# Two 16-head attention phases: score matmuls over two 64-row strips instead of 128 zero-padded rows, causal mask added by matmul, two-bank reads

### What does this kernel compute?

```python
def _L0_attn_ref(x, Wq, Wk, Wv, Wo, bo):          # causal, 16 heads of 8
    q, k, v = split_heads(x @ Wq), split_heads(x @ Wk), split_heads(x @ Wv)
    scores = jnp.einsum('bhqd,bhkd->bhqk', q, k)
    scores = jnp.where(jnp.tril(jnp.ones((n, n), dtype=bool)), scores, -jnp.inf)
    attn = jax.nn.softmax(scores / np.sqrt(HD).astype(np.float32), axis=-1)
    ctx = jnp.einsum('bhqk,bhkd->bhqd', attn, v)
    return ctx.transpose(0, 2, 1, 3).reshape(b, n, D) @ Wo + bo

def _L0_ffn_ref(...):                             # 16 heads of 4 (K, V), no mask, then a mixture of experts
    scores = jnp.einsum('bhsk,bhtk->bhst', Q[..., :KPH], K) / math.sqrt(KPH)
    attn = jax.nn.softmax(scores, axis=-1)
    ao = jnp.einsum('bhst,bhtv->bhsv', attn, V)
    ...                                           # router, 8 experts, top 2
    return hs + 0.3 * moe_out

x = _layernorm(x + _L0_attn_ref(...)); x = _layernorm(x + _L0_ffn_ref(...))
x = _layernorm(x + _L1_attn_ref(...)); x = _layernorm(x + _L1_ffn_ref(...))
```

### What was edited?

- The keys are kept in two planes (`kp`) instead of four: plane 0 holds the even heads of a job, plane 1 the odd ones, so that each half of 64 rows holds one head and 32 zero rows. A score matmul contracts over 64 rows, and two heads (rows 0 to 63 and 64 to 127) are given to TensorE one after the other on different row strips, into different banks.
- `max` makes two heads in two banks, and VectorE reads both with one reduce_max. On the diagonal two bf16 matmuls (identity times mask) add the mask in PSUM, in place of the tensor_tensor_reduce.
- `score` is cut in units of two, one and one heads; the three score banks are used in turns of two, one, one, and ScalarE reads both banks of a pair at once. In `attn1` a unit spans two key chunks of 256 columns.
- Each plane of keys is written by one instruction of 1,024 columns (ScalarE plane 0, VectorE plane 1); the clearing of `kpad` by GpSimd and its 52 transfers are gone. Queries are made once per group of heads, by VectorE.
- The order of the steps is computed from assumed times per column of VectorE and ScalarE. In the first job of each phase, every `max` unit also issues two dummy matmuls (`keep_warm`) of 512 columns.

```diff
-        self.kpad = sb("kpad", [P, G, HG, S], F32R)
+        self.kp = sb("kp", [P, 2, G, S], F32R)
...
+        self.each = 1 if causal else BANK // qw
+        self.panels = [self.chunks[c:c + self.each] for c in range(0, len(self.chunks), self.each)]
+        self.units = [(p, j, heads) for p in range(len(self.panels)) for j, heads in ((0, 2), (1, 1), (3, 1))]
+        self.maxima = [(c, x, j) for x in self.halves for c in range(qw // P) for j in range(2)]
+    def first(self, p):
+        return max(0, P * self.panels[p][0] - self.q0) if self.causal else 0
+    def width(self, p):
+        return self.each * self.qw - self.first(p)
...
 def attention_steps(jobs, late):
...
     for n, job in enumerate(jobs):
...
+        if n >= 2:
+            vector = max(vector, ready[n - 2])
+        if job.g not in made:
+            made[job.g] = True
+            timed += [(vector - KEYS_AHEAD, ("keys", job.g, 0)), (vector - KEYS_AHEAD + 0.1, ("queries", job.g, 0))]
+        before = vector - 1.0
+        for i, (c, x, j) in enumerate(job.maxima):
+            timed.append((before, ("max", n, i)))
+            before, vector = vector, vector + 2 * job.keys(c, x) * VECTOR_NS + VECTOR_FIXED
+        timed.append((vector + 0.4, ("top", n, 0)))
+        ready.append(vector + 2.0)
...
+    scalar, lagging = 0.0, []
+    for n, job in enumerate(jobs):
+        if ready[n] > scalar + 2.0:
+            for panel in lagging:
+                weigh(scalar + 1.5, *panel)
+            lagging = []
+        scalar = max(scalar, ready[n])
+        before = scalar - 0.5
+        for i, (p, j, heads) in enumerate(job.units):
+            timed.append((before, ("score", n, i)))
+            if not j:
+                lagging.append((n, p))
+                if len(lagging) > LAG:
+                    weigh(before, *lagging.pop(0))
+            before, scalar = scalar, scalar + heads * job.width(p) * SCALAR_NS + SCALAR_FIXED
+    for panel in lagging:
+        weigh(scalar + 1.5, *panel)
     return [s for _, s in sorted(timed, key=lambda x: x[0])]
-MAX_FROM, MAX_TO, TOP_AT, KEYS_AT, RECIPROCAL_AT, INVERSE_AT = -0.3, 0.7, 0.8, 0.0, 0.1, 2.6
 LAG = 2
+VECTOR_NS, VECTOR_FIXED, SCALAR_NS, SCALAR_FIXED, KEYS_AHEAD = 1.04e-3, 0.15, 0.83e-3, 0.17, 4.0
 WORK_STEPS = ("max", "top", "keys", "queries", "inverse", "sums", "spread", "pack")
-WORK, TILES = 4, 3
...
+WORK = 2
+TURNS = (0, 1), (2,), (0,), (1, 2), (0,), (2,)
+RING, OUTPUTS = 4, 4
...
+    banks = Banks(ph, [K.psum[:, 2 * i:2 * i + 2, :] for i in range(WORK)])
+    o_ps = K.bank(7)
...
+    unit_banks, user = [], {}
+    for at in range(len(unit_no)):
+        taken = TURNS[at % len(TURNS)]
+        unit_banks.append((taken, max(user.get(b, -1) for b in taken)))
+        user.update(dict.fromkeys(taken, at))
...
+    def tile(at, w):
+        taken = unit_banks[at][0]
+        return K.psum[:, WORK * 2 + taken[0]:WORK * 2 + taken[-1] + 1, 0:w]
...
-                    at, a = keys_no[n, i], slice(BANK * i, BANK * i + BANK)
-                    banks.read(sp, work[kind, n, i])
-                    if clear:
-                        sp.wait_ge(s_clear, at - DIRECT + 1)
-                    for j in range(HG):
-                        r = slice(32 * j, 32 * j + 32)
-                        sp.dma_start(kpad[r, n, j, a].bitcast(F32), kc[at % 2][r, :].bitcast(F32)).then_inc(s_kd[at], 16)
...
-            if clear:
-                for g, x in [k for k in keys_no if keys_no[k] >= DIRECT]:
-                    pool.memset(kpad[:, g, :, BANK * x:BANK * x + BANK].bitcast(F32), 0.0).then_inc(s_clear, 1)
...
+                if kind == "weigh" and jobs[n].on_diagonal(i):
+                    a = jobs[n].first(i)
+                    x = pr[panel_no[n, i] % RING][:, :, a:a + P]
+                    pool.wait_ge(s_p, panel_units[n, i])
                     pool.affine_select(x, x, [[0, HG], [1, P]], ALU.is_ge, zero, base=0,
                                        channel_multiplier=-1).then_inc(s_sel, 1)
...
                 if kind == "keys":
-                    at = keys_no[n, i]
-                    if at == 0:
-                        w = banks.filled(act, work[s])
-                        for j in range(HG):
-                            act.activation(kpad[:, n, j, BANK * i:BANK * i + BANK], w, ACT.Identity,
-                                           bias=hb.onerow[:, j:j + 1], scale=hb.rows[:, j:j + 1]).then_inc(s_kd[at], 1)
-                        act.wait_ge(s_kd[at], HG)
-                        act.sem_inc(banks.free[work[s][0]], 1)
-                    elif at >= DIRECT:
-                        w = banks.filled(act, work[s])
-                        if at >= DIRECT + 2:
-                            act.wait_ge(s_kd[at - 2], 16 * HG)
-                        act.activation(kc[at % 2][:], w, ACT.Identity,
-                                       bias=hb.onerow[:, HG:]).then_inc(banks.free[work[s][0]], 1)
-                if kind in ("queries", "top"):
+                    w = banks.filled(act, work[s])
+                    act.activation(kp[:, 0, n, :].rearrange("p (x k) -> p x k", x=NB), w, ACT.Identity,
+                                   bias=hb.onerow[:, 0:1], scale=hb.rows[:, 0:1]).then_inc(s_k, 1)
...
                 if kind == "score":
                     job = jobs[n]
-                    c, j, heads = job.tiles[i]
-                    at, a, w = tile_no[n, i], job.first(c), job.width(c)
+                    p, j, heads = job.units[i]
+                    at, a, w = unit_no[n, i], job.first(p), job.width(p)
                     act.wait_ge(s_st, at + 1)
-                    if chunk_no[n, c] >= RING:
-                        act.wait_ge(s_pv, chunk_no[n, c] - RING + 1)
-                    act.activation(pr[chunk_no[n, c] % RING][:, j:j + heads, a:a + w],
-                                   tiles[at % TILES][:, 0:heads * w].rearrange("p (j q) -> p j q", q=w),
-                                   ACT.Exp, scale=scale).then_inc(s_p, 1)
+                    if panel_no[n, p] >= RING:
+                        act.wait_ge(s_pv, panel_no[n, p] - RING + 1)
+                    act.activation(pr[panel_no[n, p] % RING][:, j:j + 2 * heads - 1:2, a:a + w], tile(at, w), ACT.Exp,
+                                   scale=scale).then_inc(s_p, 1)
...
+                if kind == "keys":
+                    w = banks.filled(dve, work[s])
+                    dve.wait_ge(s_k, keys_no[n] + 1)
+                    dve.tensor_scalar(kp[:, 1, n, :].rearrange("p (x k) -> p x k", x=NB), w, hb.rows[:, 1:2],
+                                      hb.onerow[:, 1:2], ALU.mult, ALU.add).then_inc(banks.free[work[s][0]], 1)
...
-                    dst = mx[:, n % 2, c, x, j:j + heads] if len(job.halves) == 2 else \
-                        mz[:, c, 32 * j + MROW:32 * (j + heads):32]
-                    if job.diagonal(c, x):
-                        for h in range(heads):
-                            last_read = dve.tensor_tensor_reduce(
-                                w[:, keys * h:keys * h + keys], w[:, keys * h:keys * h + keys], K.maskq[:, BANK - keys:], -1.0, BIG,
-                                ALU.add, ALU.min, dst[:, h:h + 1])
-                    else:
-                        last_read = dve.reduce_max(dst, w[:, 0:heads * keys].rearrange("p (j k) -> p j k", j=heads),
-                                                   AX.X, negate=True)
-                    last_read.then_inc(banks.free[work[s][0]], 1)
+                    dst = mx[:, n % 2, c, x, j::2] if len(job.halves) == 2 else \
+                        mz[:, c, 32 * j + MROW::64]
+                    dve.reduce_max(dst, w[:, :, 0:keys], AX.X, negate=True).then_inc(banks.free[work[s][0]], 1)
...
                 if kind == "keys":
                     w = banks.claim(pe, work[s])
-                    pe.matmul(w, hb.pick[:, 0, n], hb.hi[0][:, BANK * i:BANK * i + BANK], start=True, stop=False)
-                    pe.matmul(w, hb.pick[:, 1, n], hb.lo[0][:, BANK * i:BANK * i + BANK], start=False,
-                              stop=True).then_inc(banks.full[work[s][0]], 1)
-                if kind in ("queries", "top"):
-                    job, w = jobs[n], banks.claim(pe, work[s])
+                    for x in range(NB):
+                        a = slice(BANK * x, BANK * x + BANK)
+                        pe.matmul(w[:, x, :], hb.pick[:, 0, n], hb.hi[0][:, a], start=True, stop=False)
+                        last_pass = pe.matmul(w[:, x, :], hb.pick[:, 1, n], hb.lo[0][:, a], start=False, stop=True)
+                    last_pass.then_inc(banks.full[work[s][0]], 1)
...
                 if kind == "max":
                     job = jobs[n]
-                    c, x, j, heads = job.maxima[i]
-                    w, keys = banks.claim(pe, work[s]), job.keys(c, x)
+                    c, x, j = job.maxima[i]
+                    w, keys, q = banks.claim(pe, work[s]), job.keys(c, x), job.q0 + P * c
                     if n + i == 0:
```

(91 more changed lines are left out.)

105 lines of the change are left out of this document (47 added, 58 removed).

### What does the profiler show before the change?

How to read it: one execution, slowest core, us unless ns; L and a number is a source line. 1 busy time by engine, 2 the same in 40 slices (tenths; PEclk the granted TensorE clock), 3 DMA queues, 4 the chain that set the end, 5 groups by cost and what they waited for, 6 DMA issues and landing times. The chain is left out here.

```text
span 472.7 us, 7398 instructions; the slowest of 8 cores (459.6 to 472.7 us)
## 1 busy us (share of the span) xinstructions
PE 412.0 (87%) x2493; PEld 255.2 (54%) x2493; DVE 281.8 (60%) x736; ACT 244.7 (52%) x473; POOL 92.5 (20%) x136
## 2 busy tenths in 40 slices
PE   5889999999999888867899995986898998997892
PEld 2445555555545644444566563953564554544892
DVE  2389986868437601438777701636678779673533
ACT  1516466766776552344466784548284243323453
POOL 5361001111114221200000001304001366510000
PEclk9899999999999998698899997788589599999798
DMA  6111120100000000001205200962525000000000
GB/s 164 21 24 44 28 61 24 26 6 5 7 7 3 10 6 1 0 1 28 49 23 148 77 5 4 299 197 44 134 44 134 1 1 1 1 1 1 1 1 11
DMA packets 25721, 19.45 MB, mean 41 GB/s; under 512 B 11380, under 2 KB 22452, under 8 KB 25300
## 3 DMA queue, kind: packets, MB, share of 16 engines
q1 hardware_dynamic: 25252, 17.81, 15.0%
q0 software_dynamic: 432, 1.18, 0.9%
HBM read 11.75 MB, written 1.18 MB: 27 GB/s over the span
## 5 line engine op out<-in xcount | busy, mean ns | idle before, releaser
L546 ACT ACTIVATE attn_pr<-psum 128x512 f32<-128x512 f32 (+1 forms) x216 | 112.6, 586 | 51.7 <-PE psum L677 51.3
L605 DVE TENSOR_REDUCE attn_mx<-psum 128x1 f32<-128x512 f32 x128 | 82.6, 685 | 18.4 <-PE psum L665 17.9
L665 PE MATMUL psum<-kpad,qp 128*128 128x512 f32 (+3 forms) x256 | 87.7, 397 | 6.0 <-DMA kpad<-attn_kc 2.4
L677 PE MATMUL psum<-qp,kpad 128*128 128x256 f32 (+3 forms) x320 | 80.8, 340 | 1.8 <-ACT attn_pr L546 1.3
L601 DVE CUSTOM_DVE_ANT_0 psum<-psum,maskq_sb 128x128 f32<-128x128 f32 (+3 forms) x128 | 59.2, 520 | 29.6 <-PE psum L665 29.3
L665 PEld LDWEIGHTS psum<-kpad,qp 128*128 128x128 f32 x256 | 44.3, 191 | 46.5 <-issue 28.7
L677 PEld LDWEIGHTS psum<-qp,kpad 128*128 128x128 f32 x320 | 53.7, 194 | 24.3 <-ACT attn_pr L546 14.2
L690 PE MATMUL psum<-attn_pr,v 128*32 128x256 f32 (+3 forms) x640 | 62.3, 462 | 0.4 <-POOL attn_pr L503 0.2
L503 POOL TENSOR_SCALAR_AFFINE_SELECT attn_pr<-attn_pr 128x512 f32<-128x512 f32 x32 | 20.4, 636 | 85.9 <-ACT attn_pr L546 85.9
L1282 ACT ACTIVATE attn_p<-psum 128x512 f32<-128x512 f32 (+3 forms) x40 | 17.9, 468 | 32.7 <-PE psum L1392 32.6
L510 POOL TENSOR_TENSOR attn_ct<-attn_oe,attn_inv 128x512 f32<-128x512 f32 (+1 forms) x7 | 7.9, 1122 | 124.1 <-ACT attn_inv L563 124.1
(11 more groups left out here) (184 smaller groups left out, 624.5 us busy)
## 6 DMA issues: line engine op xcount, KB each, us to landing
ex_w<-in_w SPq DMA_DIRECT2D x44, 128.0 KB, 3.2
kpad<-attn_kc SPq DMA_DIRECT2D x52, 64.0 KB, 2.0
pick<-in_pick POOLq DMA_DIRECT2D x1, 1024.0 KB
attn_qa<-attn_qa SPq DMA_DIRECT2D x2, 512.0 KB, 4.1
attn_kb<-attn_ka SPq DMA_DIRECT2D x2, 512.0 KB, 4.5
attn_values<-attn_vs SPq DMA_DIRECT2D x2, 512.0 KB, 3.8
ex_w<-attn_values SPq DMA_DIRECT2D x2, 512.0 KB
ex_w<-in_x SPq DMA_DIRECT2D x2, 256.0 KB, 4.4
```

The lines of the kernel that those rows point to most:

```text
L546: act.activation(pr[chunk_no[n, c] % RING][:, j:j + heads, a:a + w], tiles[at % TILES][:, 0:heads * w].rearrange("p (j q) -> p j q", q=w), ...
L605: last_read = dve.reduce_max(dst, w[:, 0:heads * keys].rearrange("p (j k) -> p j k", j=heads), AX.X, negate=True)
L665: last = pe.matmul(w[:, keys * h:keys * h + keys], qp[:, job.g, q:q + P], kpad[:, job.g, j + h, BANK * x:BANK * x + keys], start=True, sto ...
L677: last = pe.matmul(tiles[at % TILES][:, job.at(c, h)], kpad[:, job.g, j + h, P * c:P * c + P], qp[:, job.g, job.q0 + a:job.q0 + job.qw], s ...
```

### What were the times without the change?

| | before |
|---|---|
| time, median of 3 runs | 473.04 us (472.07 to 474.81) |
| span of the profiled execution, slowest core | 472.7 us (cores: 459.6 to 472.7 us) |
| TensorE busy | 412.0 us (87% of the span) |
| TensorE weight loads | 255.2 us (54%) |
| VectorE busy | 281.8 us (60%) |
| ScalarE busy | 244.7 us (52%) |
| GpSimd busy | 92.5 us (20%) |

### What happened to the run time?

New time over old: 1.122, so slower.

The changed kernel takes 532.94 us (median of 4 runs, 530.07 to 535.77) beside 473.93 us for the kernel before on the same chip: a ratio of 1.122 (95% interval 1.112 to 1.133). It is slower by 12%.

What follows compares the result with a forecast made beforehand. TensorE bounds both attention phases; once relieved, VectorE and ScalarE do. Causal phase 162 to about 130 us, the other 69 to 60: 473 - 32 - 9 = 432, plus 4 for the clock, gives 436 us, between 418 and 460.

Steps and rivals of the forecast that it cites:

- TensorE loses half of its score time: Both attention phases: two heads on different row strips run at once, saving TensorE about 58 and 26 us, leaving some 95 and 40.
- a less busy TensorE costs 4 us by its clock: Whole kernel: 4 us added for stretches where a less busy TensorE is granted a clock below 0.98 and 0.95.
- VectorE and ScalarE then set the time: Attention phases: both engines become the limit, near 95 us in the causal phase and 43 to 45 in the other.
- 15 us of waits in the causal phase: Engines wait for each other by the common order, say 15 us in the causal phase and 2 us in the other.
- 0.1 us a pair: VectorE and ScalarE reads: two banks at once save only the fixed part, perhaps 0.1 us a pair.
- the mask's separate reads go for nothing: VectorE in the attention phases: the mask's separate reads go too; no size of its own was given.
- The way it gave for the other side: Strips run in turn, TensorE stays at 153 and 66 us plus mask matmuls and dummies, clock drops: about 485 us; slower 0.07.

### Why was the prediction wrong?

It forecast 436 us and gave 0.07 to slower; the kernel took 532.9 us.

**The main cause.** The largest part of the loss that a run shows is the two-bank buffers between TensorE and VectorE: with nothing changed in the kernel before but its four work banks, taken as two pairs, it takes 502.9 us instead of 474.6 (+28.3), as only two units instead of four are then between TensorE and VectorE, and each waits longer for the other. With the mask by matmul alone it takes 485.0 us, with pairs and mask together 506.7 us (+32.2). The changed kernel with its score matmuls over all 128 rows takes 522.6 us, and with its strips 532.9 us (+10.4). The 15.9 us between 506.7 and 522.6 us belong to what is left: the key planes written at once, the queries made once by VectorE, the score units with their order, and the dummies (32 matmuls more; all dummies of the 522.6 us kernel together kept TensorE busy 36.7 us, for 26.7 before). These weren't separated further. Two of them, put back one at a time in the 522.6 us kernel, made it worse: the old order 537.2 us, one-bank score units 532.2 us.

**That TensorE loses half of its score time.** This step failed. The strips do run at once: a one-head unit and the `max` pair behind it start within 0.01 us. But a pair of 512 columns costs 0.42 to 0.43 us from start to start at full clock, and the same pair over 128 rows costs 0.56 to 0.57 us. That is a saving of a quarter and not of half. A pair of 256 columns on strips costs 0.31 us, so about 0.2 us of the 0.43 (an estimate from these two) doesn't go by the columns, and the groups here are of one or two matmuls, between weighing on column strips and matmuls over the whole array. Where two mask matmuls follow, even that is gone: they add 0.22 us behind strips and 0.09 us behind 128 rows, so that pair and mask take 0.65 and 0.66 us. The Trainium skill, "TensorEngine Tiling (Array Packing)", section Tiling Modes under Key Properties, says that a change of the tiling mode makes TensorE drain; the trace agrees, by those 0.22 and 0.09 us. Two of three score units, too, are of one head and have no partner unless the next one is issued with it; where one was followed by a `max` pair, the three matmuls took 0.62 us on strips and 0.81 us on 128 rows, again about a quarter less. TensorE's busy time in the causal phase went from 157 to 196 us, where 95 was forecast.

**That a less busy TensorE costs 4 us by its clock.** Mis-sized. The causal phase was granted 0.76 of 2.4 GHz on the profiled core, 0.76 to 0.83 over all, which is long stretches at 1.2 GHz. With nothing changed but the score matmuls, which then used 128 rows instead of 64 (the heads no longer separated), the clock was 0.93 to 0.98. The Trainium skill, "TensorE: Matmul & The Clock Gate", Part 1, says that the clock goes by how busy the array has been lately. Over the phase TensorE's busy share was the same in both kernels, 87 to 89% and 88 to 89%, but half clock lengthens it (a 512-column score matmul lasted 0.62 us there and 0.39 at full clock); at full clock, between 84 and 128 us, it was 39.5 of 44 us with strips and 40.7 with 128 rows. In both the clock fell behind gaps; with strips it then stayed at half for most of 40 to 84 us, with 128 rows for 7 us. So the strips bring the lower clock. Whether the fewer rows in use do it, or the shorter pairs with more room between them, no run separates. What the clock was worth here: with the strips undone, and each pair slower by 0.15 us for it, the kernel gained 10.4 us net. A 512-column dummy ahead of each later max unit brought the clock of the causal phase to 0.84 and cost 19 us.

**That VectorE and ScalarE then set the time, near 95 us of work each, with 15 us of waits in the causal phase.** The work was put about 10 us too low for VectorE and about right for ScalarE: 105.3 and 98.7 us in the changed kernel, and 96.0 us for VectorE in the kernel before with pairs and mask matmuls. The waits were the miss. That phase took 220 us, and 130 were forecast. The prediction counted only what a two-bank read saves (it said 0.1 us a pair, and 0.07 to 0.17 us was measured) and not what it takes: the same four banks hold two units instead of four, VectorE can't begin before both heads are made, each small step holds two banks, and TensorE's one queue had 2.4 us of weighing and scores between two units. Which of these weighs most isn't separated. In the kernel before with nothing but the pairs VectorE stood up to 2.0 us ahead of a read, 15.8 us in all before the unmasked reads and 47.0 us before the masked ones, where it had been 7.7 and 29.3 us. Between 36 and 60 us, where it had been busy 23.3 of 24 us, it was busy 18.8, and 19.8 to 20.0 on cores whose clock stayed at 1.00. By the points at which the maxima of the first four jobs were in the queries, 5, 5, 4 and 3 us had been lost, 20.6 us by the end of the causal phase, and 7.3 us more in the second attention. A part of that is the clock, which fell to half twice before 68 us on the profiled core. It is a small part: on the core with the highest clock, 0.940 for 0.948, the span still grew by 27.6 us.

**That the mask's separate reads go for nothing.** The sum had no term for the matmuls that replace them. The mask by matmul took 7.7 us off VectorE and put 13.8 us on TensorE, the engine that the prediction itself had named as the limit of the kernel before; alone it costs 10.4 us, and in the changed kernel, with strips around it, leaving the mask matmuls out gave back 13 us.

**The way it gave for the other side** was strips that run one after the other, with mask matmuls and dummies on top and a clock brought down by gaps, at 485 us. The strips run together, and the mask's work and the lower clock did come; the largest part, the buffering, was not in it.

### What carries over to other kernels?

Before merging two buffers into one double buffer, count units in flight and not banks: where one in-order queue feeds two readers, halving the units can cost more than a fixed part of a read ever gives back (28 us here, for 0.07 to 0.17 us a pair of reads). Between groups of other shapes, row strips of 512 columns saved a quarter and not half, and a short matmul of another shape behind a pair ate that; what they give in long runs of one shape no run here shows. Work moved off a reader onto the engine that sets the time was a loss here, though the reader looked slow.

### What did the runs show of the hardware that was not expected?

- The granted clock of the causal phase was 0.76 to 0.83 with score matmuls over 64 rows and 0.93 to 0.98 over 128 rows, in kernels that differ only in these rows and the data in them, with TensorE busy for 87 to 89% of the phase in both.
- Two 64-row matmuls of 512 columns on different strips cost 0.42 to 0.43 us between group starts; two 128-row ones cost 0.56 to 0.57 us in the same place. Two bf16 matmuls of 128 columns cost 0.21 to 0.24 us where a 64-row matmul follows and 0.09 to 0.10 us where a 128-row one does.
- VectorE's maximum over two banks of 512 columns took 1.22 us in one instruction, against 1.39 us in two by themselves; in a row of four banks it was 2.35 against 2.48 us.
